# A ViT block with a mixture of experts: sorting each token's two copies by expert, and running the experts on blocks of 512 sorted copies

## The chip, the cores and the metric

One NeuronCore of a Trainium2 chip runs the whole kernel as one program. The metric is the device time in microseconds (us) of one execution, and the median of the runs is compared. A profile of one execution gives the span, that is the time from its first to its last instruction.

The engines are TensorE (PE, with its weight loads as PEld), VectorE (DVE), ScalarE (ACT), GpSimd (POOL) and SyncE (SP, which here issues DMAs). Each works through its own list of instructions in order, and waits on semaphores that the others raise.

## The reference

32 images of 224 x 224 pixels are cut into 1024 patches each and embedded into 64 features; with a class token an image has 1025 tokens, so there are 32,800. Then comes a scan mixer with a batch norm, a layer norm, causal attention with 4 heads, and a mixture of 8 experts of which each token uses two. What the change touches:

```python
flat = _rmsnorm(x, ln2_w).reshape(-1, Cx)          # 32800 x 64
probs = softmax(flat @ router_w.T)                  # 8 experts
tp, ti = top_k(probs, 2)
tp = tp / (sum(tp) + 1e-09)
weights = sum(tp[..., None] * one_hot(ti, 8), axis=1)   # two of eight are not 0
for e in range(8):
    hh = silu(flat @ w1[e].T) * (flat @ w3[e].T)    # 64 -> 170
    out = out + weights[:, e:e + 1] * (hh @ w2[e].T)  # 170 -> 64
return x + out
```

The reference runs every expert on every token and weighs the results.

## The kernel before

The kernel is a row of stages, each a block of its own that ends when all engines are done: `load_weights`, `mix` (the scan mixer), `normalize` (batch norm and both norms ahead of attention), `attend`, and `route_and_mix_experts`. Between the stages the data goes through DRAM, with the features on the partitions: two images side by side fill 128 partitions, and a row is 1026 columns long. Semaphores start at 1, and every wait is written out by hand.

**`normalize`** goes through 8 turns of four images (two pairs, `k` = 0 and 1). A turn's DVE and ACT steps alternate; at its head DVE's `n_h` (L746) waits until the stores of the turn before have landed, since it writes the tile that they read. It stores `h2`, `z` and `hn`.

**`attend`** works image by image. All engines follow one list, `ORDER`: 18 sets of scores and values of the image at hand are interleaved with 41 maxima of the scores of the next image (`take_max`, L1144, DVE out of two PSUM banks that PE fills) and with the projections of the one after. POOL has only `split_up` there (L1051 to L1059, five instructions that cut queries and keys into three bf16 parts); it starts when the last output of the image before has been read. The output projection leaves tokens on the columns, and DVE adds `z` to it (L1206).

**`route_and_mix_experts`** takes 16 pairs of images. For a pair there are 72 units: three column chunks of 342 x two images x four pairs of experts x three chunks of hidden rows. A unit is four f16 products for the gate and the up path (L1804, each as a high and a low half of the weights), a Silu on ACT (L1593), a product of both on DVE (L1721) and one f32 product down (L1828). Every expert is run on every token; the results are multiplied by the spread-out weights (L1742) and added on POOL (L1551). The routing of the next pair (12 steps of `choose`) lies between the units on DVE.

Of the kernel before, what the change touches and what calls it, by code (L numbers as in the profile page):

```python
# [14 lines left out]
BF16 = mybir.dt.bfloat16  # L15
F16 = mybir.dt.float16
# [4 lines left out]
P = 128  # L21
D = 64
# [13 lines left out]
PAIRS = NE // 2  # L36


CHUNKS = ((0, 114), (228, 112), (114, 114))

# [6 lines left out]

C_IDENT = 0
C_MEAN = C_IDENT + P
C_HALF = C_MEAN + P  # L50
C_FOLD = C_HALF + P
C_DEN = C_FOLD + P
C_MASK_Q = C_DEN + P
C_MASK_K = C_MASK_Q + P
C_SPREAD = C_MASK_K + P
C_FIRST = C_SPREAD + 2 * PAIRS * P
C_COS = C_FIRST + 9 * 2 * NE
# [11 lines left out]
def shape_constants():  # L69
# [9 lines left out]
    same = (np.arange(P)[:, None] % D == np.arange(D)[None, :]).astype(np.float32)  # L79
    c[:, C_FOLD:C_FOLD + D] = same  # L80
# [4 lines left out]
    for b in range(2):  # L85
        for p in range(PAIRS):
            for part in range(3):
                for m in range(P):
                    c[part * 32 + b * NE + 2 * p + m // D, C_SPREAD + (b * PAIRS + p) * P + m] = 1
    c[:, C_FIRST:C_COS] = np.tile(NE - np.arange(NE), 9 * 2)  # L90
# [8 lines left out]
def start_counts(nc, counts):  # L99

    with nc.Block() as block:
        @block.gpsimd
        def _(pool):
            for x in counts:
                pool.sem_inc(x, START)


class Chip:


    def __init__(self, nc, ctx, images):
# [16 lines left out]
        self.o_w = sb("o_w", D)  # L128
        self.router = sb("router", 2 * NE)

        self.w1 = sb("w1", 2 * PAIRS * 3 * P, F16)
        self.w3 = sb("w3", 2 * PAIRS * 3 * P, F16)
        self.unscale = sb("unscale", 2)
        self.w2 = sb("w2", PAIRS * 3 * P)
        self.ident16 = sb("ident16", P, BF16)
        self.mask_q16 = sb("mask_q16", P, BF16)
        self.mask_k16 = sb("mask_k16", P, BF16)
        self.spread16 = sb("spread16", 2 * PAIRS * P, BF16)
# [21 lines left out]
def load_weights(nc, chip, dram):  # L160

    consts, vec = chip.consts, chip.vec
    with ExitStack() as ctx:
# [3 lines left out]
        def natural(name, cols):  # L167
            return ctx.enter_context(nc.sbuf_tensor("nat_" + name, [P, cols], F32))
# [7 lines left out]
        n_w1 = natural("w1", PAIRS * 3 * P)  # L176
        n_w3 = natural("w3", PAIRS * 3 * P)
        n_w2 = natural("w2", PAIRS * 2 * HID)
        w1, w3 = natural("w1_turned", PAIRS * 3 * P), natural("w3_turned", PAIRS * 3 * P)
# [4 lines left out]
        cleared = [n_small[:, :], n_o[:, :], n_c[:, :], n_w2[:, :], chip.dt_w[:, :], w1[:, :], w3[:, :],  # L184
                   chip.w2[:, :], chip.pos[:, :], chip.v("ln_eps"), chip.v("rms_eps"), ones[:, :],
                   chip.v("eps_product")]
        values = {9: LN_EPS, 10: RMS_EPS, 11: 1.0, 12: RMS_EPS * LN_EPS}
# [10 lines left out]
            (n_o[0:D, :], chip.o_w[:, :], None),  # L198
            (router[0:2 * NE, :], chip.router[:, :], "ln2"),
# [5 lines left out]
        for i in range(PAIRS * 3):  # L205
            first, rows = CHUNKS[i % 3]
            for n, w in ((n_w1, w1), (n_w3, w3)):
                turns.append((n[0:rows, i * P:(i + 1) * P], w[:, i * P:i * P + rows], "ln2"))
            at = i // 3 * 2 * HID + first
            turns.append((n_w2[:, at:at + rows], chip.w2[0:rows, i * P:(i + 1) * P], None))  # L210
# [6 lines left out]
        peaks = sem("peaks")  # L217
        bank = chip.bank

        def w_dram(name, m):  # L220

            w = dram[name]
            return bass.AP(w.tensor, CHUNKS[m][0] * D, [[D, CHUNKS[m][1]], [2 * HID * D, PAIRS], [1, D]])
# [5 lines left out]
        for b in range(2):  # L229
            r = slice(D * b, D * (b + 1))  # L230
            e = slice(NE * b, NE * (b + 1))
# [6 lines left out]
                (router[e, r], dram["L0_ffn_router_w"]),  # L238
# [351 lines left out]
def normalize(nc, chip, dram, images):  # L590
# [3 lines left out]
    with ExitStack() as ctx:  # L594
# [30 lines left out]
        def rows(name, image):  # L625
            return bass.AP(dram[name].tensor, image * (D * TP), [[TP, P], [1, TP]])
# [714 lines left out]

UNITS = 3 * 2 * PAIRS * 3
# [540 lines left out]
```

## Time and profile before

| | us |
|---|---|
| median of 3 runs | 4797.38 |
| lowest and highest | 4786.34, 4806.15 |
| span of the profiled execution | 4785.3 |

The profiled execution's own time is not listed beside its span; the lowest run is 1.0 us above that span and the median 12.1 us. Over the span PE is busy for 3881.1 us (81%), DVE 2790.3 us (58%), ACT 1910.2 us (40%) and POOL 704.8 us (15%). A busy PE is not a PE at its peak, since the ends of its pipelined matmuls are modelled; the share of a stage is read beside what its engines wait for. PEclk is the share of TensorE's full clock that was granted.

### The profile page before, as it was taken

The page shows a single profiled execution, that of the slowest core. Times are in us where ns is not written, and L with a number is a line of the kernel's source. Part 1 is how long each engine was busy: PE and PEld are TensorE (multiplying, and loading weights), DVE is VectorE, ACT ScalarE, POOL GpSimd, SP SyncE. Part 2 cuts the span into 40 slices and gives each one's busy share as a digit, 9 for nine tenths or more (in the row PEclk, how much of TensorE's full clock was granted, in tenths as well). Part 3 has the DMA queues.
Part 4 walks back from the last instruction along what each step waited for, and adds up shares of the span by engine and source line. Part 5 has one row for each costly group of instructions (what it writes and reads, how often), then busy time and mean ns, then how long its engine had stood idle before and what let it go on. Part 6 is the DMA issues. An engine that isn't in the chain of part 4 may idle for free. (4 is left out here: it accounts for less than half of the span.)

```text
span 4785.3 us, 73166 instructions
## 1 busy us (share of the span) xinstructions
PE 3881.1 (81%) x21708; PEld 1951.4 (41%) x21708; DVE 2790.3 (58%) x4750; ACT 1910.2 (40%) x3324; POOL 704.8 (15%) x504
## 2 busy tenths in 40 slices
PE   1566653388888888888888869999999999999999
PEld 0222321134444444444444434444444444444444
DVE  2365553356777666776667745555555555555555
ACT  0223325313443333333334334444444444444444
POOL 1000000021211112111122101111111111111111
PEclk7788876669999999999999979999999999999999
DMA  3455426533443334433333300000000000000000
GB/s 64 97 117 115 104 84 189 153 72 64 82 75 65 63 64 78 76 68 63 64 75 76 70 25 19 19 19 19 19 19 18 19 19 19 19 19 19 19 12 16
DMA packets 171412, 274.31 MB, mean 57 GB/s; under 512 B 64016, under 2 KB 114704, under 8 KB 167900
## 3 DMA queue, kind: packets, MB, share of 16 engines
q1 hardware_dynamic: 165476, 270.50, 26.0%
q10 hardware_dynamic: 5720, 1.25, 0.2%
q8 instruction: 96, 1.57, 0.1%
q14 instruction: 120, 0.98, 0.1%
HBM read 141.89 MB, written 81.86 MB: 47 GB/s over the span
## 5 line engine op out<-in xcount | busy, mean ns | idle before, releaser
L1721 DVE SCALAR_TENSOR_TENSOR e_hidden<-psum,unscale,e_gate 114x342 f32<-114x342 f32 (+1 forms) x1154 | 658.3, 573 | 716.1 <-ACT e_gate L1593 652.0
L1144 DVE TENSOR_REDUCE a_maxima<-psum 128x1 f32<-128x512 f32 (+4 forms) x1353 | 828.8, 646 | 362.5 <-PE psum L1256 218.3
L1804 PE MATMUL psum<-e_halves,w 128*114 128x342 f16 (+1 forms) x4616 | 934.9, 325 | 72.5 <-ACT e_gate L1593 68.8
L1100 ACT ACTIVATE a_probs<-psum 128x516 f32<-128x516 f32 (+5 forms) x1152 | 630.0, 596 | 891.9 <-PE psum L1282 455.0
L1828 PE MATMUL psum<-e_hidden,w 114*64 114x342 f32 (+2 forms) x2304 | 918.9, 481 | 0.0
L1593 ACT ACTIVATE e_gate<-psum,unscale 114x342 f32<-114x342 f32 (+1 forms) x1154 | 624.6, 544 | 715.2 <-PE psum L1804 711.7
L1804 PEld LDWEIGHTS psum<-e_halves,w 128*114 128x114 f16 (+1 forms) x4616 | 553.4, 134 | 599.7 <-ACT e_gate L1593 437.6
L1252 PE MATMUL psum<-a_split 96*128 96x512 bf16 (+3 forms) x1584 | 493.7, 357 | 114.4 <-DVE a_maxima L1144 108.3
L1279 PE MATMUL psum<-a_biased 99*128 99x258 bf16 (+5 forms) x2304 | 428.9, 288 | 5.1 <-DMA a_biased<-scratch_shift 4.4
L1297 PE MATMUL psum<-a_probs,a_values 128*32 128x258 f32 (+4 forms) x4608 | 374.5, 394 | 0.0
L1828 PEld LDWEIGHTS psum<-e_hidden,w 114*64 114x64 f32 (+2 forms) x2304 | 281.8, 156 | 210.7 <-issue 137.9
L1252 PEld LDWEIGHTS psum<-a_split 96*128 96x128 bf16 x1584 | 157.5, 105 | 505.1 <-DVE a_maxima L1144 332.9
L1279 PEld LDWEIGHTS psum<-a_biased 99*128 99x128 bf16 (+1 forms) x2304 | 218.8, 101 | 183.1 <-issue 108.4
L1051 POOL TENSOR_TENSOR a_qk<-a_by_cos,a_by_sin 96x1026 f32<-96x1026 f32 x34 | 79.9, 2351 | 1415.0 <-DVE a_x L1206 1359.4
L1551 POOL TENSOR_TENSOR e_added<-e_added,e_weighed 128x342 f32<-128x342 f32 x192 | 174.5, 909 | 760.8 <-DVE e_weighed L1742 760.8
L1614 ACT ACTIVATE e_spread<-psum 128x342 f32<-128x342 f32 x384 | 175.0, 456 | 266.0 <-PE psum L1837 266.0
L1256 PE MATMUL psum<-mask_q,ident 128*128 128x128 bf16 x1056 | 234.3, 245 | 0.0
L1551 POOL TENSOR_TENSOR e_added<-e_weighed 128x342 f32<-128x342 f32 x96 | 88.0, 917 | 910.7 <-DVE e_weighed L1742 910.7
L1742 DVE TENSOR_TENSOR e_weighed<-psum,e_spread 128x342 f32<-128x342 f32 x384 | 193.9, 505 | 6.2 <-PE psum L1828 3.3
L1282 PE MATMUL psum<-mask_k,ident 128*128 128x128 bf16 x1024 | 194.8, 232 | 0.0
L1837 PE MATMUL psum<-e_turned,spread 96*128 96x342 bf16 x384 | 120.8, 315 | 40.4 <-issue 21.8
L442 ACT ACTIVATE sq<-xc 128x1026 f32<-128x1026 f32 x16 | 16.9, 1059 | 329.1 <-DVE xc L483 329.1
(237 smaller groups left out, 4133.5 us busy)
## 6 DMA issues: line engine op xcount, KB each, us to landing
pixels<-x SPq DMA_DIRECT2D x224, 190.8 KB
a_biased<-a_split SPq DMA_DIRECT2D x33, 1154.2 KB, 9.0
a_split<-scratch_parts SPq DMA_DIRECT2D x204, 128.2 KB, 4.8
scratch_parts<-a_parts SPq DMA_DIRECT2D x34, 577.1 KB, 3.7
a_split<-scratch_parts SPq DMA_DIRECT2D x204, 64.1 KB, 5.0
a_hn<-scratch_hn SPq DMA_DIRECT2D x35, 256.5 KB, 5.3
e_x<-scratch_x SPq DMA_DIRECT2D x17, 513.0 KB, 3.8
e_h<-scratch_h SPq DMA_DIRECT2D x17, 513.0 KB, 4.9
```

The lines of the kernel that those rows point to most:

```text
L1100: act.activation(pr[(2 * x + half) % RING][0:keys, :, 0:n], psum[0:keys, b:b + 2, 0:n], ACT.Exp, scale=HD ** -0.5)\
L1144: dve.tensor_reduce(to, got, AX_X, ALU.max).then_inc(max_taken, 1)
L1252: ins = pe.matmul(bank[b][:, a * n:(a + 1) * n], x[0:SPLIT, h + a, P * tile:P * (tile + 1)], x[0:SPLIT, NH + (h + a) // 2, first:first + n ...
L1256: ins = pe.matmul(bank[b][:, (a + 1) * n - P:(a + 1) * n], chip.ident16[:, :], chip.mask_q16[:, :], start=False, stop=True)
L1279: ins = pe.matmul(bank[b][0:keys, 0:n], x[0:BIASED, NH + half, P * j:P * j + keys], x[0:BIASED, 2 * half + a, first:first + n], start=True ...
L1282: ins = pe.matmul(bank[b][:, 0:P], chip.ident16[:, :], chip.mask_k16[:, :], start=False, stop=True)
L1297: ins = pe.matmul(summed[32 * h:32 * (h + 1), first - lo:hi - lo], v[m.slot][:, j, h // 2, :], pr[(2 * t + h // 2) % RING][:, h % 2, 0:n], ...
L1551: pool.tensor_tensor(to[:, :], (weighed[(g - 1) % 2] if p == 1 else to)[:, :], weighed[g % 2][:, :], ALU.add).then_inc(adds, 1)
L1593: act.activation(gate[r][0:n_rows, :], bank[A_BANKS[x % 2]][0:n_rows, 0:THIRD], ACT.Silu, scale=chip.unscale[0:n_rows, 0:1]).then_inc(gate ...
L1721: dve.scalar_tensor_tensor(hidden[r][0:n_rows, :], bank[B_BANKS[x % 2]][0:n_rows, 0:THIRD], chip.unscale[0:n_rows, 1:2], gate[r][0:n_rows, :],
L1804: ins = pe.matmul(bank[bk[x % 2]][0:n_rows, 0:THIRD], weights[:, at:at + n_rows], third(halves[slot][b], c), start=part == 0, stop=part == 1)
L1828: pe.matmul(bank[OUT_BANKS[g % 2]][outputs, 0:THIRD], chip.w2[0:rows_, w + outputs.start:w + outputs.stop], hidden[x % HIDDEN_RING][0:rows ...
```

## The change

The experts' stage is replaced by three stages, and its routing moves into attention. `normalize` now turns its results so that tokens lie on the partitions: it stores rows of 136 floats (`zh`: z, z times the router, and h). `attend` multiplies its output by weights that are extended by the router's 8 columns, and routes the image before (`before`) while it works on the image at hand: 36 named steps (`ROUTE`) are put after maxima in `ORDER`, on ACT, DVE, PE and POOL. The inverse root is taken on POOL by three Newton steps. A rank product counts for each copy how many went to its expert earlier; from that comes its row in a DRAM tensor `sorted`, where each expert has a region of 33,792 rows. POOL scatters the two copies of each token there (66 words of 4 bytes: the f16 high and low halves, the slot, the weight) by 16 indirect DMAs of 128 rows per image. After the last image its own routing and that of the 32 last tokens (`END`, `LAST`) follow.

`plan` turns the 8 counts into a table of 136 blocks of 512 copies (row and expert) and fills the regions' ends. `run_experts` takes the blocks: SP reads row and expert from the table and loads copies and the expert's weights (8 blocks ahead); PE turns the copies, goes up in halves of 85 rows and down; DVE weighs; POOL scatters the results by 4 indirect DMAs to `slots`, two rows per token. `combine` adds both rows of a token to its base and stores the output. `load_weights` also stores the experts' weights to DRAM.

The core of the diff (the repeated bodies that only move are left out):

```diff
@@ normalize, PE
+                for k in range(2):
+                    pe.wait_ge(s["rows_ready"], START + TURNS * (2 * i) + k)
+                    for t in range(TILES):
+                        ins = pe.transpose(bank[6 + t // 4][:, t % 4 * P:(t % 4 + 1) * P], h[k][:, t * P:(t + 1) * P],
+                                           chip.const(C_IDENT))
...
+                    for t in range(FIRST_Z):
+                        ins = pe.matmul(bank[6 + t // 3][:, t % 3 * 2 * XL:(t % 3 + 1) * 2 * XL],
+                                        z[k][:, t * P:(t + 1) * P], chip.z_ext[:, :], start=True, stop=True)
...
@@ normalize, ACT (ahead of the Ln of the variance)
+                    for b in range(2):
+                        ins = act.activation(rows[k][:, b, :, XL:ZH].rearrange("p (c t) d -> p c t d", c=2),
+                                             got[:, :, :, b, :], ACT.Copy)
...
@@ normalize, SP
-                for ready, tile, to in (("h_ready", h, "h2"), ("z_ready", z, "z"), ("hn_ready", hn, "hn")):
+                    sp.dma_start(pair("hn", 4 * i + 2 * k), hn[k][:, :]).then_inc(stored[k], 16)
...
+                        sp.dma_start(bass.AP(dram["zh"].tensor, at, [[ZH, P], [P * ZH, TILES], [1, ZH]]),
+                                     rows[k][:, b]).then_inc(stored[k], 16)
@@ attend, the order
+ROUTE = """square power mean halved guess logit best gap exp high mark mark_max first rest best2 exp2 mark2 mark2_weigh mark2_max
+    second both rank counts offsets places base sum share plus weight1 weight2 slots slot_step pick place rows""".split()
...
+        if pause:
+            pause -= 1
+        elif steps:
+            step = steps.pop(0)
+            mixed.append((step, 0) if step == "rank" else ("route", step))
+            pause = step in ("square", "guess", "exp2")
...
@@ attend, POOL
+            def route(m, rows, tiles):
...
+                pool.wait_ge(routed, done(m, "guess"))
+                pool.tensor_tensor(of(half), of(mean), of(one_half), ALU.mult).then_inc(route_pools, 1)
+                after("half")
+                for a in range(3):
+                    if a > 0:
+                        after(f"root_{a}")
+                    pool.tensor_tensor(of(factor), of(rstd), of(rstd), ALU.mult).then_inc(route_pools, 1)
...
+                    pool.tensor_tensor(of(rstd), of(rstd), of(factor), ALU.mult).then_inc(route_pools, 1)
+                after("root_3")
...
+                pool.wait_ge(routed, done(m, "rows"))
+
+                pool.tensor_tensor(passed[:, 0:1], passed[:, 1:2], passed[:, 1:2], ALU.add)
+                for a in range(2 * tiles):
+                    at = a if tiles == TILES else a * TILES
+                    pool.indirect_dma_start(
+                        dram["sorted"], bass.IndirectOffsetOnAxis(to_row[0:rows, at:at + 1], 0),
+                        as_i32[0:rows, at // TILES, at % TILES, :], None).then_inc(scattered, 16)
+
+            def turn(i, k, alone):
+                now, _, later, _, before = turn_images(i, k)
+
+                split_up(later, now.times(len(SHARED), PROLOGUE_SHARED))
+                if not alone:
+                    route(before, P, TILES)
@@ attend, DVE (one of 31 steps)
+                elif step == "logit":
+                    dve.wait_ge(route_pools, pool_done(m, "root_3"))
+                    dve.tensor_tensor(lg, xt[m.slot][0:rows, 0:tiles, D:XL], all_experts(rstd), ALU.mult)\
+                       .then_inc(routed, 1)
@@ run_experts
+            with pool.Fori(0, rounds) as i:
+                for r in range(E_RING):
+                    m = TokenBlock(i, r)
+                    pool.wait_ge(passes, blocks(m))
+                    pool.wait_ge(weighed, blocks(m, 1))
+
+                    pool.tensor_tensor(passed[:, 0:1], passed[:, 1:2], passed[:, 1:2], ALU.add).then_inc(passes, 1)
+                    for a in range(SUBS):
+                        pool.indirect_dma_start(dram["slots"], bass.IndirectOffsetOnAxis(slots[r][:, a, :], 0),
+                                                outs[r][:, a * D:(a + 1) * D], None, bounds_check=SLOTS - 1,
+                                                oob_is_err=False).then_inc(stored[r], 16)
...
+            with pe.Fori(0, rounds) as i:
+                for r in range(E_RING):
+                    go_up(TokenBlock(i, r), 1, False)
+                    go_up(TokenBlock(i, r + 1), 0, False)
+                    turn(TokenBlock(i, r + 2), False)
+                    go_down(TokenBlock(i, r))
```

## Rows read from the trace of the kernel before

**Rows 1.** Windows, one per stage: busy time by engine, granted clock, DMA share.

```profile
core 0: us, PE busy (x) PEld busy (x) DVE busy (x) ACT busy (x) POOL busy (x), PEclk, DMA share, GB/s
0.00:78.00 78.00, 12.77 (x58) 10.02 (x58) 30.42 (x76) 0.00 (x0) 12.64 (x18) 0.85 0.27 59
78.00:692.00 614.00, 362.68 (x832) 169.15 (x832) 318.11 (x287) 153.26 (x136) 2.02 (x4) 0.77 0.44 97
692.00:936.00 244.00, 80.25 (x196) 44.73 (x196) 82.17 (x79) 123.09 (x116) 0.00 (x0) 0.68 0.62 185
936.00:2783.00 1847.00, 1596.71 (x12421) 763.68 (x12421) 1262.06 (x2116) 687.96 (x1349) 371.67 (x177) 0.91 0.37 69
2783.00:4785.00 2002.00, 1828.65 (x8201) 963.87 (x8201) 1097.54 (x2194) 945.86 (x1723) 318.51 (x306) 0.94 0.07 19
```

**Rows 2.** Lines of the experts' stage (busy us, mean ns, idle before).

```profile
L1804 PE MATMUL psum<-e_halves,w 128*114 128x342 f16 x4595 | 929.3, 325 | 72.5 <-ACT e_gate L1593 68.8 <-DVE e_hidden L1721 3.7
L1828 PE MATMUL psum<-e_hidden,w 114*64 114x342 f32 x2298 | 916.0, 481 | 0.0
L1721 DVE SCALAR_TENSOR_TENSOR e_hidden<-psum,unscale,e_gate 112x342 f32<-112x342 f32 x1150 | 656.1, 573 | 708.9 <-ACT e_gate L1593 644.7 <-PE psum L1804 43.8 <-PE psum L1828 14.8
L1593 ACT ACTIVATE e_gate<-psum,unscale 114x342 f32<-114x342 f32 x1149 | 622.0, 544 | 712.3 <-PE psum L1804 709.0
```

**Rows 3.** Timeline of DVE over one image of attention (start us, length us).

```profile
2668.70 0.42 DVE L1206 TENSOR_TENSOR a_x<-a_z,psum 64x258 f32<-64x258 f32 x1 [0.81 <-PE psum L1339]
...
2676.92 1.16 DVE L1144 TENSOR_REDUCE a_maxima<-psum 128x1 f32<-128x384 f32 x2 [0.81 <-PE psum L1256]
...
2709.31 1.29 DVE L1144 TENSOR_REDUCE a_maxima<-psum 128x1 f32<-128x512 f32 x2 [0.68 <-PE psum L1256]
...
2722.61 0.42 DVE L1206 TENSOR_TENSOR a_x<-a_z,psum 64x258 f32<-64x258 f32 x1 [1.28 <-PE psum L1339]
```

**Rows 4.** Timeline of POOL in the same image: first and last of five.

```profile
2669.20 2.36 POOL L1051 TENSOR_TENSOR a_qk<-a_by_cos,a_by_sin 96x1026 f32<-96x1026 f32 x1 [44.27 <-DVE a_x L1206]
...
2678.24 1.99 POOL L1059 TENSOR_TENSOR a_parts<-a_rest,a_parts 96x1026 bf16<-96x1026 f32 x1
```

**Rows 5.** Attention's maxima products in the page's costliest groups.

```profile
L1252 PE MATMUL psum<-a_split 96*128 96x512 bf16 (+3 forms) x1584 | 493.7, 357 | 114.4 <-DVE a_maxima L1144 108.3
```

**Rows 6.** POOL's instructions by source line (ns: lowest, median, highest).

```profile
L1551 POOL TENSOR_TENSOR e_added<-e_added,e_weighed x192: 903/909/917, 2836.2 to 4777.9; 128x342 f32<-128x342 f32 x192
L1536 POOL TENSOR_TENSOR e_base<-e_x,e_h x1: 2356/2356/2356, 2789.5 to 2789.5; 128x1026 f32<-128x1026 f32 x1
L1558 POOL TENSOR_TENSOR e_base<-e_x,e_h x16: 3337/3343/3359, 2847.1 to 4689.2; 128x1026 f32<-128x1026 f32 x16
```

**Rows 7.** Timeline of DVE's routing steps ahead of the experts.

```profile
2812.27 0.31 DVE L1676 TENSOR_TENSOR e_prob<-e_prob,e_one_hot 128x144 f32<-128x144 f32 x1
2812.61 0.18 DVE L1678 SCALAR_TENSOR_TENSOR e_per_group<-e_best 128x18 f32<-128x18 f32 x1
```

**Rows 8.** Timeline of DVE over one turn of `normalize`.

```profile
782.05 2.36 DVE L756 TENSOR_TENSOR n_hn<-n_xc,n_both_norms 128x1026 f32<-128x1026 f32 x2
790.03 1.23 DVE L746 TENSOR_TENSOR n_h<-n_h_in,n_mixed 128x1026 f32<-128x1026 f32 x1 [5.62 <-DMA scratch_hn<-n_hn]
...
816.86 1.23 DVE L746 TENSOR_TENSOR n_h<-n_h_in,n_mixed 128x1026 f32<-128x1026 f32 x1 [4.94 <-DMA scratch_hn<-n_hn]
```

**Rows 9.** Timeline of SP: twelve DMAs in one image of attention.

```profile
2683.89 5.44 SPq L968 DMA_DIRECT2D a_split<-scratch_parts  x12
```

**Rows 10.** DMA issues of the mixer (KB each).

```profile
pixels<-x SPq DMA_DIRECT2D x224, 190.8 KB
```

**Rows 11.** Timeline of PE: the value projection, nine products in eighteen passes.

```profile
2665.28 2.02 PE L1228 MATMUL psum<-v_w,a_hn 128*128 128x32 f32 x18
```

**Rows 12.** Timeline of PE in the mixer, with the idle time ahead of it.

```profile
539.77 7.20 PE L548 MATMUL psum<-xc,c_w 32*128 32x342 f32 x12 [10.13 <-DVE xc L521]
```

**Rows 13.** Window of the mixer that holds these matmuls.

```profile
539.00:546.00 7.00, 6.23 (x11) 3.80 (x12) 3.08 (x3) 0.00 (x0) 0.00 (x0) 0.50 0.49 100
```

More of the change, by code:

```diff
@@ L104, in _ @@
             for x in counts:
-                pool.sem_inc(x, START)
+                pool.sem_inc(x, start)
 class Chip:
@@ L997, in _ @@
             load_hn(second)
-            load_z(first)
+            load_zh(first)
+            load_zh(second)
             sp.wait_ge(v_ready, START + 1)
@@ L1064, in _, with turn @@
+            def turn(i, k, alone):
+                now, _, later, _, before = turn_images(i, k)
+                split_up(later, now.times(len(SHARED), PROLOGUE_SHARED))
+                if not alone:
+                    route(before, P, TILES)
+            for k in range(2):
+                turn(0, k, k == 0)
+            with pool.Fori(1, images // 2) as i:
                 for k in range(2):
-                    now, _, later, _ = turn_images(i, k)
-                    split_up(later, now.times(len(SHARED), PROLOGUE_SHARED))
+                    turn(i, k, False)
@@ L1069, in _ @@
+            route(END, P, TILES)
+            route(LAST, images, 1)
+            pool.wait_ge(scattered, 16 * (2 * TILES * images + 2))
         @block.scalar
@@ L1117, in _ @@
+            for k in range(2):
+                turn(0, k, k == 0)
+            with act.Fori(1, images // 2) as i:
+                for k in range(2):
+                    turn(i, k, False)
+            for m, rows, tiles in ((END, P, TILES), (LAST, images, 1)):
+                for step in ROUTE:
+                    route(m, step, rows, tiles)
         @block.vector
@@ new lines, in _ @@
+            for k in range(2):
+                turn(0, k, k == 0)
+            with dve.Fori(1, images // 2) as i:
+                for k in range(2):
+                    turn(i, k, False)
+            for step in ROUTE:
+                route(END, step, P, TILES)
+            dve.wait_ge(last_read, START + 32)
+            dve.tensor_tensor(xt[0][0:images, 0, :], last[0][0:images, :], zh[0][0:images, 0, 0:XL], ALU.add)\
+               .then_inc(last_joined, 1)
+            for step in ROUTE:
+                route(LAST, step, images, 1)
@@ L1864, in build @@
+    scratch("last", [images, XL])
+    scratch("base", [TOKENS, D])
+    scratch("up", [NE, P, 8 * HALF_HID], F16)
+    scratch("down", [NE, HALF_HID, 2 * D])
+    scratch("sorted", [SORTED_ROWS, ROW], I32)
+    scratch("slots", [SLOTS, D])
     with ExitStack() as ctx:
@@ L1869, in build @@
         attend(nc, chip, dram, images)
-        route_and_mix_experts(nc, chip, dram, images)
+        plan(nc, chip, dram)
+        run_experts(nc, chip, dram)
+        combine(nc, chip, dram)
 def kernel(**inputs):
```

1424 lines of the change are left out of this document (824 added, 600 removed).

## The prediction, made before the changed kernel was run

> **What bounds it now.** I read the windows by stage first, since the change touches each stage differently [rows 1]. The reader is to see that attention (1847 us) and the experts (2002 us) are four fifths of the span, that PE is busy for 86% and 91% of them at a granted clock of 0.91 and 0.94, and that POOL, which is to get most of the new work, is busy for a fifth of attention. The lines of the experts' stage come next [rows 2]: f16 products up and f32 products down fill PE, and ACT and DVE wait for PE. That stage is bound by the amount of PE's work. In attention PE's longest waits are for DVE's maxima [rows 5]: the two are coupled through two banks, so what holds DVE up holds PE up two maxima later. The timelines of DVE and POOL over one image say when things are due [rows 3, 4]. `normalize` is a chain: its next turn begins 5.6 us after DVE ran out of work, when the stores have landed [rows 8].
>
> **The unknown price.** Let c be the time that POOL needs to issue one indirect DMA of 128 rows. No row shows one. From below: SP issues twelve DMAs in 5.44 us, 0.45 each [rows 9]. From above: 2.36 us, POOL's longest instruction of attention [rows 4]. POOL writes 128 row addresses itself, so the nearest row is its 128x342 addition of 0.91 us [rows 6]; I take 1.05, about the geometric middle of the ends (1.03). There are 16 such DMAs per image and 4 per block, so much hangs on c. The Trainium skill (SBUF — State Buffer, "A bandwidth-pool intuition that's wrong (but worth ruling out)") gives 0.62 us for a DMA issued from GpSimd alone and 3.1 us under a VectorE copy in a two-port mode. By the first the sum below would be about 4045 us, by the second about 6400 (estimates from that page); no run so far shows either.
>
> **Setup.** Twelve more weight turns on DVE, some 0.3 us each by a 144-column step [rows 7], are 4 us; storing 1.74 MB of weights and waiting for it, at the 185 GB/s of `normalize` [rows 1], is 9 us. 78 becomes 91. `mix` stays at 614.
>
> **`normalize`.** A turn takes 816.86 - 790.03 = 26.8 us [rows 8]. ACT gets two copies of 512 columns per pair ahead of the Ln, and PE's turns of the second pair wait for the first pair's copies: about 4 us. Behind `hn` DVE's copies alternate with PE's products in two banks, twice per pair: 1.2 + 1.2 + 0.9 us for the first, 2.5 + 1.2 + 1.2 + 0.9 for the second (products by [rows 11] doubled, for the clock of 0.68 there [rows 1]), 9 us. The last store of 2048 pieces lands about 8.5 us later rather than 5.6, so the head of the next turn is 3 us later. Together about 42 us, 8 turns 122 more: 366. If all of it hides the stage stays at 244; twice as much is 488. I take the middle, because every one of these steps stands in the chain.
>
> **Attention.** Routing puts 31 DVE steps between the maxima: 8-column ones near 0.18 us, 64-column ones near 0.23 by interpolation [rows 7], one reduction of 0.65, in all 6.7 us; ACT gets about 2 us, PE nothing net (nine output products near 0.24 us by [rows 11] replace three long ones). DVE is busy for 38 of the 54 us and PE waits 114 us in all for maxima [rows 1, 5], so part hides: I take 4 us of 6.7 (bounds 0 and 9).
>
> The larger item is an order. `logit` stands after the eighth maximum, which ends at 2678.08, 9.0 us after the image before gave its last output (2669.12) [rows 3]; with the five steps ahead it is due at 10.0. It waits for `root_3` on POOL. There it is queued behind `split_up` (2669.20 to 2680.23, 11.0 us [rows 4]), then 13 dependent instructions of 8 columns. By the 342- and 1026-column rows a POOL instruction costs 0.19 us plus 2.1 ns a column [rows 6], with a wait 0.27: 3.5 us. So it is ready at 14.5 even when POOL starts on time, and POOL doesn't: its 16 DMAs of the image before wait for `rows`, after the maximum that ends at 2710.60, 12.4 us before the image ends at 2723.03 [rows 3]. They take 0.2 + 16 x 1.05 = 17.0, so `split_up` starts 4.6 late, and `logit` stands for 4.6 + 14.5 - 10.0 = 9.1 us. Behind it on DVE stand the maxima and the projections; PE can run two maxima ahead, then stands too, and ACT with it. This stall repeats per image. After an idle time of 10.1 us [rows 12] PE was granted 0.50, the 1.2 GHz level, for the next 7 us [rows 13]: at 0.88 busy that costs about 3 us more. An image goes from 53.9 [rows 3] to 53.9 + 4 + 9.1 + 3 = 70, and 31 images bring 500. Behind the last come its own routing and that of 32 tokens, with nothing to cover them: 44 us to the end of 16 DMAs, 17 more for the second, less 6 us of today's tail: 55. 1847 becomes 2402. The DMAs hide: 4096 more pieces over 16 engines, at most 0.086 us each (the mixer's share of 0.44 x 614 us over 50,176 pieces [rows 1, 10]), are 22 us beside 0.37 x 54 = 20, in 70.
>
> **Experts.** The 2002 us go. `plan` is a chain of 14 DVE steps on one partition (about 9 us), then eight table reads with a DMA each and the landing: 26. A block costs PE eight products of 512 columns (1.71 us at 2.4 GHz; 2.4 by the 929.3 / 4595 us of L1804 [rows 2]; I take 1.9), four turns, 0.3, and eight f32 products at 0.25 by [rows 11] with twice the columns, 2.0: 4.2 us. ACT's two gates and a copy, 2 x 0.81 + 0.6, and DVE's two products and a weighing, 2 x 0.86 + 0.5 (scaled by columns from [rows 2]), are 2.2 each and hide. POOL needs 0.3 + 4c = 4.5 and so sets the pace: 136 x 4.5 + 12 for start and drain = 624; the floor is PE's 571 + 12. SP's reads of the table show in no row; they matter only past 1.5 us each. `combine` moves 33.6 MB: at full share 185 / 0.62 = 298 GB/s [rows 1], 113 us, with filling 125; at 185 GB/s 182. Two more stage changes are 8.
>
> **Sum.** 91 + 614 + 366 + 2402 + 26 + 624 + 125 + 8 = 4256, against 4785: 529 less. The runs' median lies 12 above the span, so 4797 - 529 = 4268, or **4270**. A microsecond of c is worth 31 x 16 + 136 x 4 = 1040.
>
> **Rivals.**
> *POOL's issue is dear (slower).* It is one price, c, paid in both stages. It decides from 1.05 + 529 / 1040 = 1.56 us. At the upper end, 2.36, the time is 4268 + 1.31 x 1040 = 5630. For it speaks that POOL is slow wherever rows show it, against it that 128 addresses are less than 128x342 sums.
> *POOL is held up by DVE.* The same addition of 1026 columns took 2.36 us when DVE was idle and 3.34 beside the experts [rows 6]. Were c stretched likewise, it would be 1.49 and the time 4726; this is the upper part of my own case. The Trainium skill (SBUF — State Buffer, "Who interferes with whom") has a VectorE instruction with two SBUF inputs contend with a GpSimd instruction that reads SBUF; the rows of the two additions agree.
> *POOL is cheap.* At 0.45 `logit` still waits 4.5 us, an image takes 64.4, and PE sets the blocks' pace: 326 instead of 500, 45 instead of 55, 583 instead of 624, so 4256 - 225 = 4031, or 4040.
> *The stall is absorbed.* If PE makes up for it, attention gains only the 4 us: 124 instead of 500, 3890. PE's 86% leaves little room for that.
>
> **Numbers.** Chances: forecast 0.60 (c from 0.6 to 1.56; its own range 4045 to 4800), cheap 0.17, absorbed 0.06, dear 0.17. The range reaches from the absorbed case to the point where dear begins: 3880 to 4800, which leaves out 0.17 to 0.2. Faster by over 0.5% is 0.81, within 0.5% (24 us, about what a measurement of this kernel can tell from no change) 0.02, slower 0.17.
>
> **What would show it.** In the changed profile: DVE's longest wait in attention is at `logit`, for POOL, near 9 us per image, with PE idle shortly after it; images lie 70 us apart; POOL issues 16 DMAs in some 17 us; blocks lie 4.5 us apart and PE waits there for POOL through the ring; `normalize` has turns of 42 us; PE's clock is under 0.9 in attention. The prediction is wrong if blocks come over 6.5 us apart (c too low), if images stay under 60 us (no stall), or if SP's table reads set the pace.

## The result, and the profile after

The changed kernel takes 4523.2 us (median; 4501.9 to 4528.1), the kernel before 4801.8 us on the same chip: ratio 0.941, 95% interval 0.938 to 0.944. It is faster by 279 us, where 529 were forecast: the forecast of 4270 us is 253 too low, inside its range (3880 to 4800), and with the right sign. The profiled execution has a span of 4520.5 us against 4785.3, 264.8 less; all that follows is counted in it.

The stages first, cut at the same events as in [rows 1]: setup, mixer, `normalize`, attention, `plan`, `run_experts`, `combine`.

```profile
core 0: us, PE busy (x) PEld busy (x) DVE busy (x) ACT busy (x) POOL busy (x), PEclk, DMA share, GB/s
0.00:90.60 90.60, 18.59 (x72) 12.77 (x72) 32.23 (x96) 0.00 (x0) 7.73 (x16) 1.00 0.28 66
90.60:712.60 622.00, 372.90 (x832) 172.88 (x832) 318.37 (x287) 153.31 (x136) 2.07 (x4) 0.79 0.44 96
712.60:1069.00 356.40, 191.39 (x628) 130.19 (x628) 113.07 (x159) 140.46 (x148) 0.00 (x0) 0.66 0.49 127
1069.00:3671.00 2602.00, 1884.83 (x12873) 892.00 (x12873) 1553.72 (x3174) 753.55 (x1514) 1111.80 (x1291) 0.76 0.30 60
3671.00:3694.00 23.00, 0.00 (x0) 0.00 (x0) 8.03 (x15) 0.00 (x0) 0.37 (x2) 0.50 0.30 106
3694.00:4432.00 738.00, 612.93 (x3820) 437.57 (x3820) 261.63 (x409) 270.20 (x412) 562.64 (x681) 0.86 0.32 89
4432.00:4520.50 88.50, 0.00 (x0) 0.00 (x0) 44.63 (x66) 0.00 (x0) 0.00 (x0) 0.50 0.97 380
```

| stage | before | forecast | measured | off by |
|---|---|---|---|---|
| setup | 78 | 91 | 90.6 | 0 |
| mixer | 614 | 614 | 622 | +8 |
| `normalize` | 244 | 366 | 356.4 | -10 |
| attention | 1847 | 2402 | 2602 | +200 |
| experts: `plan`, `run_experts`, `combine`, stage changes | 2002 | 783 | 849.5 | +66 |

So the miss is attention and, less, the experts. The price c of an indirect DMA stands in both. These are the costliest POOL lines of the page; behind the bar the mean of one, then the idle time ahead of it:

```profile
L2058 POOL DMA_INDIRECT scratch_slots<-e_outs,e_x x544 | 533.7, 981 | 147.0 <-issue 125.3
L1348 POOL DMA_INDIRECT scratch_sorted<-a_copies,a_to_row x514 | 498.6, 970 | 163.8 <-issue 163.8
```

Each keeps POOL busy for 0.97 to 0.98 us, near the 1.05 taken. But 0.30 us of idle time stand between one and the next, for which the profile names no cause, so the next one starts 1.27 to 1.28 us later. One image of attention shows what that does. First POOL (the image's last output was stored by DVE at 2590.18):

```profile
2578.53 0.20 POOL L1345 TENSOR_TENSOR a_passed<-a_passed 128x1 f32<-128x1 f32 x1 [31.25 <-DVE a_to_row L1644]
2578.88 1.03 POOL L1348 DMA_INDIRECT scratch_sorted<-a_copies,a_to_row  x1 [0.15 <-issue]
2580.22 0.96 POOL L1348 DMA_INDIRECT scratch_sorted<-a_copies,a_to_row  x1 [0.30 <-issue]
...
2597.93 0.96 POOL L1348 DMA_INDIRECT scratch_sorted<-a_copies,a_to_row  x1 [0.31 <-issue]
2598.92 2.36 POOL L1294 TENSOR_TENSOR a_qk<-a_by_cos,a_by_sin 96x1026 f32<-96x1026 f32 x1
...
2613.27 0.20 POOL L1328 TENSOR_TENSOR a_rstd<-a_rstd,a_factor 128x8 f32<-128x8 f32 x1
...
2677.31 2.38 POOL L1294 TENSOR_TENSOR a_qk<-a_by_cos,a_by_sin 96x1026 f32<-96x1026 f32 x1
2679.62 2.36 POOL L1297 TENSOR_TENSOR a_parts<-a_by_cos,a_by_sin 96x1026 bf16<-96x1026 f32 x1
2682.06 2.12 POOL L1299 TENSOR_TENSOR a_rest<-a_qk,a_parts 96x1026 f32<-96x1026 f32 x1
2684.14 2.12 POOL L1300 TENSOR_TENSOR a_parts<-a_qk,a_parts 96x1026 bf16<-96x1026 f32 x1
```

Then DVE in the same image and at the head of the next:

```profile
2590.18 0.21 DVE L1692 COPY a_last<-psum 2x72 f32<-2x72 f32 x1
...
2594.98 0.16 DVE L1538 TENSOR_SCALAR a_mean<-a_square_sum 128x8 f32<-128x8 f32 x1
...
2613.50 0.23 DVE L1549 TENSOR_TENSOR a_logit<-a_xt,a_rstd 128x64 f32<-128x64 f32 x1 [15.43 <-POOL a_rstd L1328]
...
2677.06 4.96 DVE L1538 TENSOR_SCALAR a_mean<-a_square_sum 128x8 f32<-128x8 f32 x1
...
2682.40 1.81 DVE L1541 TENSOR_SCALAR a_halved<-a_mean 128x8 int32<-128x8 int32 x1
2684.12 0.55 DVE L1480 TENSOR_REDUCE a_maxima<-psum 128x1 f32<-128x384 f32 x1
2684.59 1.70 DVE L1545 TENSOR_TENSOR a_rstd<-a_root_guess,a_halved 128x8 int32<-128x8 int32 x1
...
2691.90 0.23 DVE L1549 TENSOR_TENSOR a_logit<-a_xt,a_rstd 128x64 f32<-128x64 f32 x1 [4.54 <-POOL a_rstd L1328]
```

The reader is to see three things. The 16 DMAs run 8.7 us into the image, then come `split_up` and the 13 small instructions, and `logit` starts right behind the last of them: the wait of 15.43 us is POOL's queue, as forecast. In the next image the wait is only 4.54 us, but `mean` takes 4.96 us instead of 0.16: it stands through two of POOL's instructions and ends with the second (2681.98; DVE 2682.02). `halved` and `guess` end with POOL's next two. It is the same stall, entered earlier: while POOL works through a sum of 1026 columns, these steps of DVE stand. A maximum out of PSUM in the same stretch takes its usual 0.55 us. The Trainium skill (SBUF — State Buffer, "Who interferes with whom") has the two engines share a pair of ports, which an instruction holds from its start to its end; the rows agree. Over all 33 routings `logit` waits 322.2 us (9.8 each), and the three steps take 140.7 us, 3.8 more each time than 3 x 0.16: the stall is 13.6 us, forecast 9.1. (In the 31 images whose period is counted below it is 13.4 us; the last two routings have nothing beside them.)

PE stops as DVE does, and its granted clock falls to 0.50 there (2602 to 2617 us). Later in the image it falls a second time:

```profile
2614.39 0.61 PE L1751 MATMUL psum<-a_split 96*128 96x512 bf16 x1 [14.96 <-DVE a_maxima L1480]
```

```profile
2629.40:2638.40 9.00, 7.39 (x62) 3.40 (x60) 7.43 (x20) 3.38 (x8) 0.00 (x0) 1.00 0.01 2
2644.40:2656.40 12.00, 11.52 (x61) 4.89 (x63) 7.63 (x20) 3.59 (x7) 0.00 (x0) 0.52 0.00 0
```

(The column ahead of the last two is the granted clock: 1.00, 2.4 GHz, in the first window, 0.52, close to the 1.2 GHz level, in the second.) An image's period is read from `a_last`, for before from the third `a_x`, 31 periods each:

```profile
L1692 DVE COPY a_last<-psum x32: 209/210/211, 1214.1 to 3610.5; 2x72 f32<-2x72 f32 x32
```

```profile
1086.22 0.42 DVE L1206 TENSOR_TENSOR a_x<-a_z,psum 64x258 f32<-64x258 f32 x1 [2.09 <-PE psum L1339]
...
2777.93 0.42 DVE L1206 TENSOR_TENSOR a_x<-a_z,psum 64x258 f32<-64x258 f32 x1 [0.81 <-PE psum L1339]
```

54.6 us became 77.3. Of the 22.7 us, 13.6 are the stall; the origin of the other 9.1 (forecast: 4 for small steps, 3 for the clock) is a question for the experiments. In `run_experts` POOL sends one DMA after another without waiting for anybody; rows of one block:

```profile
4379.84 0.21 POOL L2056 TENSOR_TENSOR e_passed<-e_passed 128x1 f32<-128x1 f32 x1
4380.22 0.99 POOL L2058 DMA_INDIRECT scratch_slots<-e_outs,e_x  x1 [0.16 <-POOL e_passed L2056]
4381.51 0.98 POOL L2058 DMA_INDIRECT scratch_slots<-e_outs,e_x  x1 [0.31 <-issue]
...
4385.07 0.21 POOL L2056 TENSOR_TENSOR e_passed<-e_passed 128x1 f32<-128x1 f32 x1
```

Blocks come 5.23 us apart, and POOL still has the last four to send when DVE has finished all (4399.2 us; POOL ends at 4421.65).

### The profile page after: what moved, and what is told of

It reads as the page before. It is cut to its first block and busy times, and to the rows that moved or that the text cites. A ratio compares the mean times of both kernels' runs of the same rounds, so it can differ in the third digit from the quotient of the medians.

```text
span 4520.5 us, 62875 instructions
## 1 busy us (share of the span) xinstructions
PE 3080.6 (68%) x18225; PEld 1645.4 (36%) x18225; DVE 2331.7 (52%) x4204; ACT 1317.5 (29%) x2210; POOL 1684.6 (37%) x1993
## 5 line engine op out<-in xcount | busy, mean ns | idle before, releaser
L2058 POOL DMA_INDIRECT scratch_slots<-e_outs,e_x x544 | 533.7, 981 | 147.0 <-issue 125.3
L1348 POOL DMA_INDIRECT scratch_sorted<-a_copies,a_to_row x514 | 498.6, 970 | 163.8 <-issue 163.8
L1778 PE MATMUL psum<-a_biased 99*128 99x258 bf16 (+5 forms) x2304 | 513.5, 332 | 14.0 <-issue 14.0
L2126 PE MATMUL psum<-e_turned_x,e_up 128*85 128x512 f16 x1092 | 321.5, 448 | 0.0
L2092 DVE SCALAR_TENSOR_TENSOR e_hidden<-psum,unscale,e_gate 85x512 f32<-85x512 f32 x273 | 203.9, 747 | 198.8 <-ACT e_gate L2075 120.4
L2135 PE MATMUL psum<-e_down,e_hidden 85*128 85x64 f32 x2176 | 284.9, 287 | 2.5
L2075 ACT ACTIVATE e_gate<-psum,unscale 85x512 f32<-85x512 f32 x273 | 186.5, 683 | 306.5 <-PE psum L2126 306.5
L2135 PEld LDWEIGHTS psum<-e_down,e_hidden 85*128 85x128 f32 x2176 | 271.2, 203 | 6.9 <-DVE e_hidden L2092 6.7
L2126 PEld LDWEIGHTS psum<-e_turned_x,e_up 128*85 128x85 f16 x1092 | 143.5, 140 | 110.8 <-issue 53.7
L1549 DVE TENSOR_TENSOR a_logit<-a_xt,a_rstd 128x64 f32<-128x64 f32 (+1 forms) x33 | 7.4, 223 | 322.2 <-POOL a_rstd L1328 322.2
L1796 PEld LDWEIGHTS psum<-a_probs,a_values 128*32 128x32 f32 x4608 | 101.2, 118 | 151.8 <-issue 133.1
```

The lines of the kernel that those rows point to most:

```text
L1348: pool.indirect_dma_start(dram["sorted"], bass.IndirectOffsetOnAxis(to_row[0:rows, at:at + 1], 0), as_i32[0:rows, at // TILES, at % TILES, ...
L1778: ins = pe.matmul(bank[b][0:keys, 0:n], x[0:BIASED, NH + half, P * j:P * j + keys], x[0:BIASED, 2 * half + a, first:first + n], start=True ...
L1796: ins = pe.matmul(summed[32 * h:32 * (h + 1), first - lo:hi - lo], v[m.slot][:, j, h // 2, :], pr[(2 * t + h // 2) % RING][:, h % 2, 0:n], ...
L2058: pool.indirect_dma_start(dram["slots"], bass.IndirectOffsetOnAxis(slots[r][:, a, :], 0), outs[r][:, a * D:(a + 1) * D], None, bounds_chec ...
L2092: dve.scalar_tensor_tensor(hidden[2 * m.parity + half][0:HALF_HID, :], bank[B_BANKS[half]][0:HALF_HID, :], chip.unscale[0:HALF_HID, 1:2], ...
L2126: ins = pe.matmul(bank[banks[half]][0:HALF_HID, :], up[m.r][:, at:at + HALF_HID], turned_x[m.parity][:, :], start=part == 0, stop=part == 1)
```

## The experiments

First theory: POOL's queue stalls DVE once per image, by c; and PE's low clock follows from the stall. Second theory: the routing work on DVE, wherever it lies, makes the image long. Ratios are to the kernel before on the same chip, in brackets the 95% interval. That kernel takes 4802 us on the chip of the changed kernel and 4780 to 4789 on those of the experiments, so ratios compare better than times. Image and granted clock are means of 31 images of attention. The changed kernel, e6 and e7 have the same code in attention, and their images take 77.3, 76.2 and 77.7 us: a difference of 1.5 us between two runs says nothing.

| kernel | us | ratio | image us | clock |
|---|---|---|---|---|
| changed | 4523.2 | 0.941 [0.938, 0.944] | 77.3 | 0.77 |
| e1_newton_first | 4371.0 | 0.914 [0.911, 0.918] | 72.1 | 0.80 |
| e2_root_on_act | 4253.6 | 0.890 [0.886, 0.893] | 69.2 | 0.82 |
| e3_late_scatter | 4131.2 | 0.862 [0.860, 0.865] | 65.0 | 0.81 |
| e4_more_scatters | 4836.7 | 1.010 [1.008, 1.013] | 86.7 | 0.74 |
| e5_rank_moved | 4021.9 | 0.841 [0.839, 0.843] | 61.5 | 0.86 |
| e6_copies_on_vector | 4466.3 | 0.935 [0.933, 0.936] | 76.2 | 0.78 |
| e7_half_scatters | 4346.8 | 0.909 [0.907, 0.911] | 77.7 | 0.76 |
| e8_all_three | 4002.0 | 0.836 [0.834, 0.839] | 61.4 | 0.86 |
| e9_steps_spread | 4009.0 | 0.839 [0.836, 0.841] | 61.8 | 0.84 |
| e10_more_small_steps | 4202.6 | 0.880 [0.877, 0.883] | 67.7 | 0.82 |

### What the stall is made of: e4, e1, e2, e3

**e4_more_scatters.**

```
-                for a in range(2 * tiles):
+                for a, to in [(x, "sorted") for x in range(2 * tiles)] + [(x, "more") for x in range(extra(tiles))]:
...
-                        dram["sorted"], bass.IndirectOffsetOnAxis(to_row[0:rows, at:at + 1], 0),
+                        dram[to], bass.IndirectOffsetOnAxis(to_row[0:rows, at:at + 1], 0),
```

> POOL issues 24 instead of 16 DMAs per image in attention; the 8 additional ones write the same rows into a scratch tensor that nothing reads. First theory (POOL's issue time is paid in full, image by image, since it is ahead of `split_up` and the root): 8 x 1.265 = 10.1 us more per image, 31 images and the 10.1 us behind the last, 324 us more: about 4850, and more by some 2 us per image if PE's clock falls further. Second theory (the scatters are hidden beside PE and only their data counts): no change, 4520 +- 20.

An image took 9.4 us longer (10.1 expected), the kernel 307.5 us of span (324). The stall itself, at `logit` and the three steps, grew from 13.4 to 22.7 us. The DMAs are not hidden: each that POOL issues is paid once per image nearly in full.

**e1_newton_first.**

```
             def turn(i, k, alone):
...
+                if not alone:
+                    root(before, P, TILES)
                 split_up(later, now.times(len(SHARED), PROLOGUE_SHARED))
                 if not alone:
                     route(before, P, TILES)
```

> POOL runs the 13 instructions that lead to `root_3` ahead of `split_up`; nothing else is changed. In the changed kernel an image of attention takes 77.3 us, of which `logit` and the three steps ahead of it stand for about 13.6 us. First theory (the stall, and the slower PE behind it, are all of the growth from 54.6 us; the stall is POOL's queue): POOL's DMAs end 8.7 us after the last output of the image, the root comes 3.65 us later, at 12.4 instead of 23.3, and `logit` stands for about 4.5 us. But `split_up` is now 3.7 us later, and the first `turn` behind `logit` needs its first two sums, at 17.1; it stands for about 3.5 us. In all 8 us of stall instead of 13.6, some 2 us more from PE's clock, an image near 70 us, 31 x 7.6 = 235 us less: about 4290. Second theory (the image is long by the amount of routing work on DVE, and `logit` only collects the waiting): the wait moves elsewhere, the image stays at 75 us or more, the time above 4450.

The order on POOL alone is worth 3%, 5.2 us an image instead of the 7.6 expected. `logit`'s wait fell to 103.6 us in all, of which the last two routings, with nothing beside them, have 32.4; the other 31 wait 2.3 us each. What took its place (start, length):

```profile
2536.61 2.34 POOL L1294 TENSOR_TENSOR a_qk<-a_by_cos,a_by_sin 96x1026 f32<-96x1026 f32 x1
2536.69 2.35 DVE L1560 TENSOR_TENSOR a_logit<-a_xt,a_rstd 128x64 f32<-128x64 f32 x1 [2.98 <-POOL a_rstd L1329]
2538.91 2.34 POOL L1297 TENSOR_TENSOR a_parts<-a_by_cos,a_by_sin 96x1026 bf16<-96x1026 f32 x1
...
2541.39 0.51 DVE L1478 TENSOR_TENSOR a_by_cos<-psum,consts 96x342 f32<-96x342 f32 x1 [1.63 <-POOL a_parts L1297]
```

`logit` is free to start 0.08 us after POOL's sum, and ends with it: 2.35 us instead of 0.23. The wait of the first `turn` for `split_up` is there too, 1.63 us.

**e2_root_on_act.**

```
-ROUTE = """square power mean halved guess logit
+ROUTE = """square power log root logit
...
+                elif step == "log":
+                    act.wait_ge(routed, done(m, "power"))
+                    act.activation(mean[0:rows, 0:tiles], square_sum[0:rows, 0:tiles], ACT.Ln, scale=1.0 / D,
+                                   bias=rms_eps[0:rows, 0:1]).then_inc(route_acts, 1)
+                elif step == "root":
...
-                    dve.wait_ge(route_pools, pool_done(m, "root_3"))
+                    dve.wait_ge(route_acts, act_done(m, "root"))
```

> The reciprocal root is made on ACT by two activations of 8 columns (Ln, Exp) instead of three small DVE steps and 13 POOL instructions, so `logit` no longer waits for POOL; `split_up` and the 16 DMAs stay where they are. First theory: no stall at `logit`; what is left is the first `turn` that waits for the first two sums of `split_up`, due at 13.4 us after the image's start against 9: about 4.5 us. Half of the lost clock comes back. An image near 62 us, attention 31 x 15 = 470 us shorter, the time about 4050. Second theory (amount of work on DVE): only three steps of 0.16 us go, an image above 73 us, the time above 4380. A third outcome is possible: if Ln and Exp need their tables swapped, two loads of 1.28 us on ACT per image show, and the image is 2 to 3 us longer than the first theory says.

8.1 us an image instead of 15: 69.2 us lies between the two theories. `logit` waits for nothing any more (5.4 us over all images) but takes 2.19 us on the mean, `gap` 1.01: `split_up` still starts late, 7.3 us in the median, and now lies on DVE's two-input steps. The two tables are swapped, 1.28 us each, once per image; ACT is busy for 26 of the 69 us with them.

**e3_late_scatter.** POOL sends an image's copies one image later, behind the sums, from two sets of copies and places:

```
                 split_up(later, now.times(len(SHARED), PROLOGUE_SHARED))
                 if not alone:
                     route(before, P, TILES)
+                    if not (isinstance(i, int) and i == 0):
+                        scatter(Image(i, k - 2), P, TILES)
+                    low(before, P, TILES)
```

> As the kernel with the root on ACT, and besides POOL issues the 16 DMAs of an image one image later, behind `split_up` and the sums, from two sets of copies. Nothing of POOL's is then late for DVE. First theory: an image falls to 54.6 us plus at most 2, since the small DVE steps hide under PE and the granted clock returns to 0.9 or more: attention near 145 + 31 x 55.5 + 60 = 1925 us instead of 2603, the time about 3845. Second theory (amount of work on DVE): an image above 62 us, the time above 4050. If the DMAs themselves, or VectorE and GpSimd holding each other up, cost time wherever they lie, the image stays near 60 us.

The image is 12.3 us shorter than in the changed kernel, whose stall is 13.6; what is left of it are some 0.75 us, since `logit` and `gap` take 0.71 and 0.49 us on the mean. That part of the first theory stands. The other part fell: without a stall the image is 65.0 us, not 55.5, and the clock 0.81, not 0.9.

### The other nine microseconds: e5, e9, e10

In e3, PE stands at the `rank` exchange, first for `both`, then for `places`, and is slow behind it; the windows are of the 3 us with the second wait and of the 18 us that follow:

```profile
2536.79 0.20 PE L1813 MATMUL psum<-a_both,earlier 128*128 128x64 bf16 x1 [0.89 <-DVE a_both L1582]
...
2539.72 1.45 PE L1715 MATMUL psum<-a_hn,qk_w 128*96 128x342 f32 x2 [1.55 <-DVE a_places L1622]
```

```profile
2537.90:2540.90 3.00, 1.45 (x3) 0.55 (x3) 1.57 (x5) 0.88 (x3) 2.08 (x4) 0.69 0.65 200
2540.90:2558.90 18.00, 15.85 (x78) 6.55 (x76) 11.36 (x26) 4.54 (x9) 3.03 (x2) 0.59 0.01 4
```

**e5_rank_moved.** On top of e3:

```
-    second both rank counts offsets places base sum share plus weight1 weight2 slots slot_step pick place rows
+    second both sum share plus weight1 weight2 slots slot_step rank counts offsets places base pick place rows
...
-            pause = step in ("square", "root", "exp2")
+            pause = 2 if step == "slot_step" else step in ("square", "root", "exp2")
```

> As e3_late_scatter, whose image takes 65.0 us at a granted clock of 0.81, and only the place of the `rank` exchange in the hand-written order is changed: from behind the 24th maximum, between two projections that use the same PSUM bank, to behind the 33rd, where that bank is free, with the steps that don't need it (`sum` to `slot_step`) moved ahead of it. In e3 PE stands 0.89 us there for `both` and 1.55 us for `places`, and then runs at 0.50 for about 17 us. First theory (that exchange is what pulls the clock down, and the clock is what is left of the growth): the low stretch goes, 7 to 8.5 us of the 65.0, an image near 57 us at a clock of 0.9 or more, the time near 4131 - 31 x 7.7 = 3890. Second theory (the clock is low because of waits all over the image, or because POOL and DVE hold each other up): the clock stays under 0.84, the image above 63 us, the time above 4060.

Between the two: 3.5 us an image and a clock of 0.86. The exchange was one cause, not the only one. The clock still falls in the middle of some images, now behind a wait for a maximum. One of them:

```profile
2653.21 2.46 DVE L1592 TENSOR_SCALAR a_weight_sum<-a_weight_sum 128x8 f32<-128x8 f32 x1
2653.47 2.16 POOL L1326 TENSOR_TENSOR a_copies<-a_x_flat,a_copies 128x1024 f16<-128x1024 f32 x1
2657.39 0.34 PE L1749 MATMUL psum<-a_split 96*128 96x384 bf16 x1 [2.17 <-DVE a_maxima L1487]
```

Ahead of the maximum DVE has one long reciprocal, and ahead of that the step `plus`, 8 columns, which takes 2.46 us instead of 0.16 and ends with POOL's instruction (2655.67 and 2655.63 us). `plus` stands so in 11 of the 31 images, and these take 64.1 us, the other 20 60.1. So POOL holding up DVE, which the second theory names, is part of what is left.

**e9_steps_spread.** On top of e8 (below), no routing step from the 23rd to the 29th maximum:

```
-            pause = 2 if step == "slot_step" else step in ("square", "root", "exp2")
+            pause = 7 if step == "both" else step in ("square", "root")
```

> As e8_all_three (4002 us, an image of 61.4 us), but no routing step stands between the 23rd and the 29th maximum, where DVE also has the two long reciprocals and PE is seen to wait up to 2 us for a maximum before its clock falls; the steps move to the image's end, `rows` behind the last maximum. First theory (what is left of the growth over 54.6 us is DVE running late there, a wait of PE and the low clock behind it): PE's wait there shrinks by the 1.1 us of steps and the clock holds in most images: 58 to 60 us, 31 x 2.5 = 75 us less, near 3925. Second theory (only DVE's amount counts, wherever it lies): the same work in the same image, 4000 +- 20. If the end of the image, a chain from the last maximum to the first output of the next, takes up the moved steps, it is longer: above 4020.

No gain: 61.8 us against 61.4, as the second theory says. Where these steps lie hardly matters, other than the place of the exchange (e5). But DVE's busy time fell by 1.2 us an image (44.2 to 42.9), as `plus` doesn't stand beside POOL here, and the image didn't follow; so DVE's busy time alone doesn't set it either.

**e10_more_small_steps.** On top of e5:

```
+AGAIN = "logit best gap mark mark_max first rest best2 mark2 mark2_max second both sum".split()
...
                     if kind == "route" and not alone:
                         route(before, x, P, TILES)
+                        if x in AGAIN:
+                            c = chip.const(C_FIRST, TILES * NE)
+                            dve.tensor_tensor(more[x][:, :], c, c, ALU.add)
```

> As e5_rank_moved (4022 us, an image of 61.5 us), with 12 small DVE additions of 64 columns more per image, each behind a routing step, into tiles that nothing reads: 12 x 0.2 = 2.5 us more of DVE. First theory (DVE's small steps are paid, as DVE is late for PE in the middle of an image, and PE's clock falls for it): 2.5 us and more per image, above 64 us, the time above 4100. Second theory (they hide under PE, as most of them did by the sum of the prediction, 4 us paid of 6.7): 0.6 x 2.5 = 1.5 us per image, near 4068. If they hide wholly: 4022 +- 20.

`AGAIN` names 13 steps, so 13 additions were made per image, not 12. The windows over 31 images, first of e5, then of e10:

```profile
1205.90:3113.80 1907.90, 1631.97 (x12307) 822.17 (x12305) 1367.94 (x2884) 818.00 (x1581) 948.44 (x789) 0.86 0.37 75
```

```profile
1198.00:3298.10 2100.10, 1738.29 (x12306) 844.84 (x12304) 1507.11 (x3287) 816.68 (x1581) 949.92 (x789) 0.82 0.34 68
```

DVE is busy for 4.5 us more per image (139.2 / 31). The additions themselves are 13 x 0.21 = 2.7 us of it; for the rest some of them, and steps near them, stand beside POOL's instructions (`both` takes 1.80 us on the mean instead of 0.21). The image is 6.2 us longer: PE is idle for 2.8 us more and busy for 3.4 us more, at a lower clock. So the small steps are paid, and more than paid.

Before the change DVE was busy for 38.2 us an image (1182.97 us over the 31 periods), in e5 for 44.1: 5.9 us more, and the image is 6.9 longer. At least 1.8 of the 5.9 us are DVE standing beside POOL (`plus` 0.8, `logit` and `gap` 0.5 each), of which before the change there was none. And PE is busy for 52.6 us an image at a clock of 0.86, before for 47.9 at 0.94, but idle for only 2.2 us more: two thirds of the 6.9 us are PE running longer. So e10 shows that more small steps on DVE make the image longer, as the second theory has it. That DVE's amount of work is all of the last 6.9 us is not shown: no run takes the steps out, and POOL's holds and PE's clock go along with them.

### The other stages: e7, e6, e8

**e7_half_scatters.**

```
+SENT = SUBS // 2
...
-                    for a in range(SUBS):
+                    for a in range(SENT):
...
-                sp.dma_start(two[r][0:rows, 0:each * 2 * D], bass.AP(dram["slots"].tensor, at * (2 * D),
+                sp.dma_start(two[r][0:rows, 0:each * 2 * D], bass.AP(dram["zh"].tensor, at * (2 * D),
```

> As the changed kernel, but two of the four scatters of each expert block are left out, and the last stage reads other rows of the same size in their place, so that half of the experts' results are missing. Blocks come 5.25 us apart there, as long as POOL needs for 4 x 1.28 + 0.16 us. First theory (POOL's issue sets the pace): POOL then needs 2.9 us, and PE's own work becomes the pace, 612.9 us / 136 = 4.5 us at that clock or 4.2 at a better one; 136 x 0.75 to 1.05 = 100 to 145 us less: 4380 to 4420. Second theory (the loads of weights and rows, for which PE is seen to wait, set the pace): blocks stay 5.2 us apart, 4520.

163 us less of span, more than the 100 to 145 expected. Blocks come 4.05 us apart, POOL waits for DVE, and PE's clock in the stage is 0.98 (0.86 in the changed kernel):

```profile
4050.78 0.19 POOL L2057 TENSOR_TENSOR e_passed<-e_passed 128x1 f32<-128x1 f32 x1 [1.08 <-DVE e_outs L2099]
...
4054.83 0.19 POOL L2057 TENSOR_TENSOR e_passed<-e_passed 128x1 f32<-128x1 f32 x1 [1.09 <-DVE e_outs L2099]
```

PE's waits for the loads are 123.2 us in the changed kernel, of which 38.8 stand ahead of the first block; here 40.8 are left in all. The rest were POOL's, through the ring of eight: a buffer is loaded anew only when its scatters have landed.

**e6_copies_on_vector.** In `normalize`:

```
-                        ins = act.activation(rows[k][:, b, :, XL:ZH].rearrange("p (c t) d -> p c t d", c=2),
-                                             got[:, :, :, b, :], ACT.Copy)
+                        ins = dve.tensor_copy(rows[k][:, b, :, XL:ZH].rearrange("p (c t) d -> p c t d", c=2),
+                                              got[:, :, :, b, :])
```

> As the changed kernel, but in `normalize` the four copies of 512 columns per turn are taken from ACT to DVE, which stands 13.8 us for ACT's reciprocal root there (8.9 us before the change). First theory (the copies lengthen the turn because they stand ahead of the Ln on ACT): DVE's wait falls to about 9.5 us, a turn from 41.1 to about 37 us, 8 turns 33 us less: about 4490. Second theory (the turn is set by PE's transposes and banks, or by the landing of the stores): the turn stays within 1 us, no change that can be measured.

DVE's wait for the root fell from 13.8 to 7.7 us, but the time from the stage's first `h` to its last, seven turns later, came down from 289.6 to 276.3 us only: 1.9 us a turn instead of 4, some 15 us in all. Two pairs of copies alternating with PE's transposes now stand there instead. The span is 60 us shorter than the changed kernel's, but 36 of these lie in attention and 10 in the mixer, which the edit doesn't touch; such differences come up between runs of the same code (above, and below for the mixer).

**e8_all_three.** e5 and e6 together; no other edit.

> The root on ACT, the late scatters, `rank` at its new place and the copies on DVE together. If the parts add up: e5's time less the 33 us of the copies, near 3860 us. If `normalize` or attention fill the gap with a new wait, 3890 or above.

140 us above expected, as e5 missed its forecast by 132 and the copies theirs by half. At 0.836 of the kernel before, against 0.941, it is the fastest version measured, with e9 and e5 next to it.

## Why the prediction was right, and what it mis-sized

- **c.** The step "I take 1.05, about the geometric middle of the ends" failed in size: 1.27 us in attention, 1.28 in the experts, 0.97 of it busy and 0.30 between two issues. By the prediction's own "a microsecond of c is worth 1040", 0.22 us are 229 of the 253 us missed, 109 in attention and 120 in the experts: with c measured the same sum gives 4499. That this is so close to 4523 is in part luck (see the end).
- **The stall at `logit`.** Place, cause and sign as forecast (e1 to e4). 13.6 us instead of 9.1; 16 x 0.22 = 3.5 of the 4.5 are c. That DVE also stands at `mean`, `halved` and `guess` was not foreseen.
- **Small steps and clock, "4" and "3".** 9.1 us instead of 7. "Part hides" is not what e10 shows: 6.2 us of image for 4.5 of DVE. That small steps stand beside POOL was not counted either. The `rank` exchange was not counted as a wait: moving it is worth 3.5 us.
- **Attention's end, 55.** From the end of the last `a_last` to the first instruction of the next stage it takes 61.5 us, from the last `a_x` before 6.2: 55.3 more.
- **Blocks "4.5 us apart", set by POOL.** POOL sets the pace (e7), at 5.23. 136 x 5.23 and 27 us of start and drain make the 738 us; forecast 624. PE's floor of 4.2 was measured as 4.05.
- **`normalize`, turns of 42 us.** 41.1. DVE's wait for the root grew by 4.9 us (8.9 to 13.8) for a forecast of 4, the tail behind `hn` was 10.5 us for a forecast of 9. The head was to be 3 us later, from a landing of 8.5 us for which the prediction names no row; from DVE's last copy to the second `h` it was 5.8 us (809.0 to 814.8), before 5.6.
- **`plan` 26, `combine` 125.** 23 and 88.5: `combine` moved 380 GB/s at a DMA share of 0.97, where 298 were extrapolated.
- **Rivals.** "POOL's issue is dear" begins at c = 1.56 and "cheap" needs 0.45: neither. "The stall is absorbed": no, e3 gets 12.3 us back. "POOL is held up by DVE": no; an issue took at most 1.14 us in attention and 1.04 in the experts, and the next one starts 1.28 us later even when DVE has stopped (from 4401 us on). Of the Trainium skill's two figures (SBUF — State Buffer, "A bandwidth-pool intuition that's wrong (but worth ruling out)"; 0.62 us for a DMA alone, 3.1 beside a VectorE copy) the measurement agrees with neither. It was POOL that held up DVE.
- **Its signs.** The 16 DMAs took 20.4 us instead of some 17, images lay 77.3 us apart instead of 70, and attention's clock was 0.76. None of its three signs of being wrong came up: SP's table reads, the third, keep up with blocks 4.05 us apart in e7.
- **The mixer's 8 us** were forecast as 0. They are scatter between runs: the mixer's code is the same in all, and from its first load of pixels to the first `h` it takes 644 us in the changed kernel, 635 before and 630 to 644 in the experiments.

Two misses of the other sign, `combine` with 36 us and `normalize` with 10, cover part of what attention cost beyond c. The total agrees better with the sum than its terms do.

## What to carry to other kernels

When an in-order engine gets new work, write down its whole queue over one period, with the time from one start to the next instead of the busy time; what waits for its last item waits for all of it. A step that frees the critical engine goes ahead of bulk work in that queue, and bulk output (here the scatters) behind it, with a second buffer if need be. When two engines share ports, moving a wait is not removing it: look at which instructions lie beside each other afterwards.

## What the runs showed of the hardware

- Indirect DMAs of 128 rows leave POOL every 1.27 to 1.28 us, 0.97 of it busy, with DVE at work and with DVE stopped.
- A DVE step of 8 or 64 columns with its inputs in SBUF was seen to stand until POOL's sum of 1024 or 1026 columns ended: 4.96 us instead of 0.16 for `mean` (one input, two sums), 2.46 instead of 0.16 for `plus` (one input), 2.35 instead of 0.23 for `logit` (two). A maximum out of PSUM took its 0.55 us beside such a sum. Beside POOL's 16 DMA issues `mean` took 0.16: the issue doesn't hold DVE.
- In e3 PE had two idle times of 0.89 and 1.55 us with 1.4 us of work between them, and ran at or near the 1.2 GHz level for most of the next 18 us (granted clock 0.59 over them). Moving the exchange that caused them gave back 3.5 us an image, more than the 2.4 us of the waits.
- Ln and Exp in turns loaded a table each time, 1.28 us on ACT (e2).
